# Reordering TensorE and ScalarE work at the end of the context stage of a perceiver block

### What is the reference?

```python
# first part (dec = layernorm(x), enc = ctx_1024)
q = (dec @ Wq.T + bq); k = (enc @ Wk.T + bk); v = (enc @ Wv.T + bv)      # 16 heads of 32
kv  = einsum('bthd,bthe->bhde', k, v)
att = einsum('bqhd,bhde->bqhe', q, kv) / sqrt(32)
x = x + layer_norm(att + dec) * ln_gamma + ln_beta
# second part
q = einsum('tbm,mhd->tbhd', layernorm(x), q_weight)
...
```

### Which lines change?

On TensorE the last key-value products of batch 6 and the first product group of batch 7 go ahead of the first two attentions; the transposes of tiles 0 and 1 go ahead of the last key-value products of batch 7; and one quarter of the first projection half goes ahead of the last attention. On ScalarE the high part of the first quarter of batch 7's Gram matrix is made before the last copy of batch 6's product, and the copies of the transposed tiles are made before the spread of batch 7's key-value blocks.

```diff
             last_lower_blocks()
+            last_gh_high(0)
             m_copy(B - 2, (3,))
-            for m in range(KC):
+            for m in range(1, KC):
                 last_gh_high(m)
...
             m_copy(B - 1, (2, 3))
-            last_spread()
...
             xT_pair_high(1, 0)
+            last_spread()
             w_high(W_OUT, 1, 1)
             xT_pair_high(1, 1)
...
             group_corrections(0)
+            kv_part(B - 2, kv_bank(B - 2))
+            m_part(B - 1, 0, False)
             attend(0)
             attend(1)
-            m_part(B - 1, 0, False)
-            kv_part(B - 2, kv_bank(B - 2))
             m_part(B - 1, 1, False)
             group_corrections(1)
             m_part(B - 1, 2, False)
...
-            last_kv_part()
             transposes_1(0)
             transposes_1(1)
+            last_kv_part()
+            pe.wait_ge(w_lo, 3)
+            project_1(0, range(1))
             attend(NT - 1)
-            pe.wait_ge(w_lo, 3)
-            project_1(0, range(KC))
+            project_1(0, range(1, KC))
             transposes_1(2)
```

### Where does the old version spend its time?

The page is one execution under the profiler, slowest core; times in us unless marked ns, Lnnn a source line. Parts: engine busy times, 40 slices in busy tenths (PEclk is TensorE's granted clock), DMA queues, the critical chain, the costliest instruction groups (busy, mean ns, idle before and its releaser), DMA issues.

```text
span 554.7 us, 11916 instructions
## 1 busy us (share of the span) xinstructions
PE 542.0 (98%) x4913; PEld 463.2 (83%) x4913; DVE 377.0 (68%) x484; ACT 305.9 (55%) x565; POOL 248.1 (45%) x182
## 2 busy tenths in 40 slices
PE   9999989799999999999998999999999999999997
PEld 7989778698988989897678998988788888888886
DVE  4899787694977868592786567386595458867631
ACT  4588755986949496782724552434267633344220
POOL 2397989876766868676031601103345442000000
PEclk9999999999999999999999999999999999999999
DMA  8743453513432342305323204204934222998502
GB/s 309 260 138 81 170 172 145 189 76 114 151 97 94 126 137 76 114 3 180 116 79 87 80 4 152 77 2 144 241 86 147 76 92 79 210 251 206 151 1 76
DMA packets 31415, 69.13 MB, mean 125 GB/s; under 512 B 6928, under 2 KB 6928, under 8 KB 28432
## 3 DMA queue, kind: packets, MB, share of 16 engines
q1 hardware_dynamic: 31376, 68.58, 40.2%
HBM read 67.39 MB, written 1.18 MB: 124 GB/s over the span
## 4 chain that ended last, share of the span: by engine, by line
PE 78%; ACT 3%; DVE 2%; issue 2%; DMA 1%; POOL 0%; DVEq 0%; ACTq 0%; POOLq 0%
PE ps L372 18%; PE ps L373 17%; PE ps L374 17%; PE ps L984 7%; PE ps L1004 3%; PE ps L1008 3%; PE ps L1292 1%; PE ps L1000 1%; PE ps L995 1%; PE ps L994 1%; PE ps L999 1%; PE ps L1057 1%; ACT g L641 1%; DMA raw<-in_ctx 1%; PE ps L1275 1%
## 5 line engine op out<-in xcount | busy, mean ns | idle before, releaser
L539 POOL TENSOR_TENSOR psum_tmp<-psum_tmp,raw 128x512 f32<-128x512 f32 (+1 forms) x86 | 158.9, 1848 | 26.9 <-DVE lo L1507 18.6
L984 PE MATMUL ps<-hi 128*128 128x256 f32 (+1 forms) x384 | 119.8, 314 | 1.8 <-DVE lo L1507 1.8
L984 PEld LDWEIGHTS ps<-hi 128*128 128x128 f32 x384 | 72.7, 189 | 3.7 <-DVE lo L1507 2.2
L372 PE MATMUL ps<-hi,gh 128*128 128x512 f32 x192 | 75.0, 391 | 0.0
L374 PE MATMUL ps<-hi,gl 128*128 128x512 f32 x192 | 74.7, 389 | 0.0
L373 PE MATMUL ps<-lo,gh 128*128 128x512 f32 x192 | 74.7, 389 | 0.0
L632 ACT ACTIVATE kv<-par 32x320 f32<-32x320 f32 x112 | 52.6, 469 | 39.9 <-DVE par L1555 38.5
L589 POOL TENSOR_TENSOR sx<-sx,raw 128x512 f32<-128x512 f32 x32 | 40.9, 1293 | 73.6 <-DVE raw L1896 73.6
L1507 DVE TENSOR_TENSOR lo<-raw,hi 128x2048 fp32r<-128x2048 f32 (+1 forms) x28 | 69.5, 2483 | 2.1 <-ACT hi L610 1.8
L870 ACT ACTIVATE hi<-raw 128x2048 fp32r<-128x2048 f32 x14 | 26.8, 1917 | 62.3 <-PE ps L374 45.0
L372 PE MATMUL ps<-wvh,gh 128*128 128x512 f32 x128 | 51.2, 400 | 3.9 <-ACT mb L657 3.2
(11 more groups left out here) (226 smaller groups left out, 1202.3 us busy)
## 6 DMA issues: line engine op xcount, KB each, us to landing
raw<-in_ctx SPq DMA_DIRECT2D x22, 1024.0 KB, 4.9
raw<-in_ve SPq DMA_DIRECT2D x8, 1024.0 KB, 6.0
raw<-in_oe SPq DMA_DIRECT2D x8, 1024.0 KB, 5.6
wk<-gm_rows SPq DMA_DIRECT2D x8, 512.0 KB, 8.9
g<-gm_rows SPq DMA_DIRECT2D x8, 512.0 KB, 10.1
raw<-in_ctx SPq DMA_DIRECT2D x16, 128.0 KB, 4.3
cb<-in_ctx SPq DMA_DIRECT2D x8, 256.0 KB, 3.5
xres<-in_x SPq DMA_DIRECT2D x1, 1024.0 KB, 9.8
```

The costliest lines, as they stand in the source:

```text
L372: pe.matmul(dst, wh, xh, start=first, stop=False)
L539: pool.tensor_tensor(psum_tmp[0:k, :], psum_tmp[0:k, :] if n else rows(order[0]), rows(t)[0:k, :], ALU.add).then_inc(ctx_sum, 1)
L984: pe.matmul(dst, hi[:, t, cols], x, start=start and opens, stop=t == CH * ROWS - 1 and closes, skip_group_check=True)
```

### How long did it take before?

| | |
|---|---|
| time, median of 3 runs | 558.39 us (557.87 to 558.75) |
| profiled execution, its own time | 556.47 us |
| its span in the profile | 554.7 us |
| TensorE matmul busy | 542.0 us (98%) |
| VectorE busy | 377.0 us (68%) |
| ScalarE busy | 305.9 us (55%) |
| GpSimd busy | 248.1 us (45%) |
| TensorE's granted clock, mean | 1.00 of full speed |

### What did the forecast say?

TensorE, busy 98% of the span, was taken as the bound, so only its idle time could be won: gains of 0.82 + 0.21, some 0.5 lost, the rest from 0.83 + 0.60, sum 0.9 us; 557.5 us, range 556.6 to 558.6.

### Did it help?

New time over old: 0.9971, so close to no change.

| | before | after |
|---|---|---|
| time, median of 22 runs each | 558.02 us | 556.40 us |
| ratio after / before | | 0.9971, 95% interval 0.9959 to 0.9983 |
| profiled execution, its own time | 556.47 us | 554.94 us |
| its span | 554.7 us | 553.2 us |

The kernel became faster by 1.6 us; by the interval the gain lies between 0.95 and 2.3 us (0.17% and 0.41% of 558.02). The forecast was 0.9 us.

A forecast was written before the change was run, and what follows sets the result against it.

The forecast's parts named there:

- how much sooner VectorE's chain would bring the fourth tile: VectorE, up to the fourth tile: 3.4 us delay against about 4.4 us idle time brings its transposes about 1.0 us sooner.
- a delay of 3.4 us: VectorE's first add: moves from 275.99 to about 279.4, as the first attention also lies behind a product group of about 2.9 us.
- 4.4 us of VectorE's idle time: VectorE between 287.5 and 294.42: 2.5 us of work and about 4.4 us idle, which the later chain uses up.
- the last 0.4 us: TensorE, being 0.5 early, takes the rest of the 0.9 us gain from the waits of 0.83 + 0.60 us.
- the 0.82 us wait before the first attention: TensorE: this wait goes, as 1.30 us of key-value products run while VectorE copies the corrected blocks.
- the low parts of the first pair would start 1.0 us sooner: VectorE: low parts start near 293.4, 1.0 us sooner, as ScalarE's copies no longer stand behind the spread.
- TensorE would wait some 0.5 us before the first projection quarter: TensorE, first projection quarter: loses some 0.5 us waiting for the low parts.
- The side way: Two transposes held up by VectorE running a microsecond late delay the work behind; about 559.5 us, chance of slower 0.13.

### Why was the prediction right in its mechanism and short in its size?

The main cause of the measured outcome is that TensorE's idle time in the edited stage shrank: from the first correction product to the second projection half the trace shows 33.42 us before and 32.21 us after, 1.21 us less with the same busy time (30.96 and 30.91 us), and 249.73 us behind it in both. The timed runs give 1.6 us, with an interval from 0.95 to 2.3 us.

The step of the forecast that failed is the size of one term: how much sooner VectorE's chain would bring the fourth tile. It set a delay of 3.4 us against 4.4 us of VectorE's idle time, got 1.0 us, and entered 0.9 us as the sum. The fourth tile's transposes came 1.21 us sooner, and that is the whole gain of the stage. In TensorE's waits, the forecast took the last 0.4 us out of the 0.83 us before the fourth tile's transposes and the 0.60 us before the second projection half; all of the 0.83 us went and nothing of the 0.60. The measured 556.40 us lies 1.1 us below the forecast 557.5 and 0.2 us below the range. Of the 1.1 us, 0.3 are this term, 0.4 the time that the forecast counted from, and 0.4 lie outside the stage, with their cause open (see the end of this section).

- The forecast said that the 0.82 us wait before the first attention would be covered by the key-value products. It was: the attention follows without a wait. With only the moves around the first attentions made (key-value products and product group ahead of them) the stage took 32.46 us.
- It said that VectorE's first add would come 3.4 us later and eat up the idle time further on. It did, but the delay, one part of the mis-sized term, was smaller. The add came 278.86 + 0.29 - 275.99 = 3.16 us later, with 0.29 us for the earlier start of the stage in that execution. The forecast added up durations of neighbouring rows, and these overlap: the key-value products have a duration of 1.30 us but the next group starts 1.23 us after them, and they themselves start 0.90 us into a correction row of 1.08 us. These two overlaps are worth 0.25 us. The Trainium skill, "Perfetto Trace Analysis", section "Tensor Engine Instruction (MATMUL, LD_WEIGHTS)", says that the ends of TensorE's records are estimated; rows that overlap by 0.18 and 0.07 us fit that.
- It said that the low parts of the first pair would start 1.0 us sooner. They started 294.42 - (292.69 + 0.29) = 1.44 us sooner: 0.24 us of the difference come from the smaller delay, and 0.2 us from the same adding of durations on VectorE. The work between, the third tile's add and the four rows behind it, takes 2.48 us before and 2.47 after; but it starts 0.09 us before the normalisation ahead of it ends, and the low parts start 0.08 us before it ends, so 2.30 us pass (290.39 to 292.69) and not 2.5.
- It said that the fourth tile's transposes would come 1.0 us sooner. They came 303.71 - (302.21 + 0.29) = 1.21 us sooner. The other 0.23 us of the 1.44 were lost where VectorE's add for the fourth tile came to wait for the last attention (0.16 us of it recorded as idle).
- It said that TensorE would wait some 0.5 us before the first projection quarter. The wait was 0.60 us. That the quarter pays all the same is shown by a run of the change with the quarter put back behind the last attention: TensorE stood still for 1.23 us before that attention, and the stage took 32.52 us.
- It let VectorE's delay use up part of what the covered waits give, so that gains would not simply add up. That held: with only the moves around the first attentions the stage was 0.96 us shorter, with only the later ones (transposes, spread and projection quarter) 1.01 us, with both 1.21 us. What is lost shows as the new wait of 0.60 us before the projection quarter: it stands there when VectorE starts 3.16 us late, and is absent when the later moves are made alone.
- The side way, in which late transposes hold up all that follows, came about only to a small part. The transposes of tile 0 began at 289.89 without a wait; those of tile 1 began at 290.44, 0.05 us after VectorE's normalisation ended at 290.39, and the eight took 1.14 us to the next row's start, against 0.97 us with only the later moves made.

The forecast time, 557.5 us, was counted from a median of 558.39 us over three runs; over 22 runs the kernel before took 558.02 us. From there the stage alone leads to 556.8 us, and the measured 556.40 lies 0.4 lower. This last part is not in the stage. The code ahead of the stage is the same in all the kernels, and yet the first correction product came between 271.06 and 271.55 us in five of the seven profiled executions and at 274.75 and 274.80 in the two others. These two alone show a granted clock below 1.00 between 96 and 120 us (0.79 and 0.80 from 96 to 104, 0.89 from 104 to 120). Before and after differ there too, but with little left of it: from 80 to 88 us the granted clock was 1.00 before and 0.79 after, while a wait of TensorE for ScalarE near 100 us was 3.2 us before and 1.7 after. So the rest is taken to be scatter from ahead of the stage; it was not isolated by a run of its own.

### What carries over to other kernels?

When work is moved in front of a dependent step to fill a wait, follow the delayed step's consumer to the place where its chain meets the filling engine's again, and compare its idle time on the way with the delay; the gain is what is left over, and several such moves towards the same meeting point do not add up. Add starts, not durations, of pipelined rows. And look for idle time without a releaser between long runs of small products: a reorder that looks free by its semaphores made TensorE stand still here for 2.22 us with no large products between two runs of 128 small ones, and for 0.82 us with six, but not with twelve.

### What did the runs show of the hardware?

Two variants of the change showed a standstill of TensorE that no other engine ended, in the middle of the first attentions' 128 small products: 2.22 us where only the 128 small key-value products stood ahead of them and no large products between, and 0.82 us where six large products (half a product group) stood between. With all twelve, as in the change, there was none. The first of them was not expected. In both variants TensorE resumed at the same distance from the first correction product: 280.80 - 274.80 = 6.00 us and 277.15 - 271.06 = 6.09 us, after almost the same number of products since then (2 + 32 + 128 + 44 = 206 and 2 + 32 + 128 + 6 + 37 = 205). In the kernel after, the 206th product is the 32nd of the attention, some 6.3 us after the first correction, and nothing stops.

The view of the transfers shows the queue of instructions at work there. First the kernel with only the key-value products ahead, from 277 to 283 us, then the one with half a group ahead, from 273 to 279 us, and last the kernel after, also from 273 to 279 us; the GB/s row has 40 slices of 0.15 us each:

```profile
GB/s 41 27 14 0 0 0 109 0 0 0 0 0 0 0 0 0 0 0 0 0 0 0 0 0 0 0 0 0 0 0 0 0 109 0 0 0 0 0 0 0
...
q8 instruction: 2, 0.03, 2.5%
```

```profile
GB/s 137 137 123 109 55 14 0 0 109 0 0 0 0 0 0 0 0 0 0 0 0 0 0 0 0 0 0 0 0 0 0 0 0 0 0 0 0 0 109 0
...
q8 instruction: 2, 0.03, 2.5%
```

```profile
GB/s 123 96 109 82 109 41 41 0 109 0 0 0 0 0 0 0 0 0 0 0 0 0 0 0 0 0 0 0 0 0 0 0 0 0 0 109 0 0 0 0
...
q8 instruction: 2, 0.03, 2.1%
```

The two lone slices of 109 GB/s, about 16 KB each, are the two packets of the instruction queue in each view. In the two variants the first came near 277.9 us and near 274.2 us, and TensorE resumed some 2.9 us later in both. In the kernel after the same packet came near 274.3 us, but its 206th product, behind twelve large ones, started only 3.2 us later, at 277.51. That fits an engine that used up its instructions faster than they were brought, in stretches of small products; that the packet was TensorE's own is not shown by the trace, and no run changed the number of instructions alone, so the cause stays an inference from the equal distances. The Trainium skill, "Runtime: NRT & Kernel Launch", section "Instruction fetch mechanics", says that instructions are brought in blocks of 16 KiB while the engine runs and that this is mostly hidden. The packets' size agrees; here it would have cost 2.22 and 0.82 us.
